# Slice attention and output loop of a graph layer: column norms, block-diagonal head outputs, 512-column matmuls

### Which function is being tuned?

```python
slice_token = einsum('bhnc,bhng->bhgc', fx_mid, slice_weights) / (slice_norm[..., None] + 1e-05)
q, k, v = slice_token @ W_q, slice_token @ W_k, slice_token @ W_v
attn = softmax(einsum('bhgc,bhkc->bhgk', q, k) * SCALE)
out_slice = einsum('bhgk,bhkc->bhgc', attn, v)
out_x = einsum('bhgc,bhng->bhnc', out_slice, slice_weights)        # over 50000 rows
return x + merge_heads(out_x) @ W_out + b_out
```

### What does the change do?

The serial stage is rewritten. The norms are read as columns: four matmuls with one column turn the norm row into a 128 x 4 tile, the reciprocal acts on that, and four matmuls with a broadcast column spread it again. Some copies go to ScalarE. Every step has its own count on a semaphore, and VectorE no longer waits for each of its own steps. The values are kept in blocks with zeros beside them, so that the head outputs of two heads come out stacked on 128 partitions, and the product with W_out has four matmuls instead of eight. M is split in two halves of two chunks, and the low part of the first group of wT is made ahead of that.

In the output loop ML and MH lie side by side in one tile of 512 columns. wTH is multiplied by both in one matmul; wTL by MH alone, into the second half of the bank. VectorE adds the two halves and x1 in two operations. A tile takes a whole bank.

```diff
-                pe.matmul(bank[0][:, :], pick_last[:, :], zt[:, 1, :], start=True, stop=True).then_inc(tp, 1)
+                for c in range(HC):
+                    last = pe.matmul(bank[0][:, c:c + 1], zt[:, 1, c * P:(c + 1) * P], last_row[:, :],
+                                     start=True, stop=True)
...
+                for h in range(HEADS // 2):
+                    tokens(h)
+                pe.wait_ge(by_vector, V["norm_r"])
+                for c in range(HC):
+                    last = pe.matmul(bank[2][0:HD, c * P:(c + 1) * P], norm_r[:, c:c + 1].to_broadcast([P, HD]),
+                                     ident[:, :], start=True, stop=True)
...
                 for h in range(HEADS):
-                    last = pe.matmul(bank[1][0:HD, hs(h)], val[:, hs(h)], attT[:, hs(h)], start=True, stop=True)
...
-                for h in range(HEADS):
-                    last = pe.matmul(bank[2 + h // 2][:, (h % 2) * D:(h % 2 + 1) * D],
-                                     oT[:, (h // 2) * P:(h // 2 + 1) * P], wo[:, h, :], start=True, stop=True)
+                    last = pe.matmul(bank[2][:, hs(h)], val[:, h // 2, h % 2].rearrange("p a d -> p (a d)"),
+                                     attT[:, hs(h)], start=True, stop=True)
...
+                for c in range(HC):
+                    last = pe.matmul(bank[6 + c // 2][:, (c % 2) * D:(c % 2 + 1) * D], o2[:, c, :], wo[:, c, :],
+                                     start=True, stop=True)
...
-                                to = bank[2 * r + q][:, t * D:(t + 1) * D]
+                                to = bank[2 * (2 * r + q) + t]
...
-                                    pe.matmul(to, wTH[:, r, at], ML[:, k, :], start=(k == 0), stop=False)
-                                    pe.matmul(to, wTL[:, r, at], MH[:, k, :], start=False, stop=False)
-                                    last = pe.matmul(to, wTH[:, r, at], MH[:, k, :], start=False,
+                                    pe.matmul(to[:, :], wTH[:, r, at], MLH[:, k, :], start=(k == 0), stop=False)
+                                    last = pe.matmul(to[:, D:2 * D], wTL[:, r, at], MLH[:, k, D:2 * D], start=False,
                                                      stop=(k == HC - 1))
...
-                            v.tensor_tensor(res[:, r, q * 2 * D:(q + 1) * 2 * D], bank[2 * r + q][:, :],
-                                            x1g[:, x_slot, q * 2 * D:(q + 1) * 2 * D], ALU.add).then_inc(added, 1)
+                            sums, pair = res[:, r, q * 2 * D:(q + 1) * 2 * D], banks[2 * r + q]
+                            v.tensor_tensor(by_tile(sums), pair[:, :, D:2 * D],
+                                            by_tile(x1g[:, x_slot, q * 2 * D:(q + 1) * 2 * D]),
+                                            ALU.add).then_inc(half_added, 1)
+                            v.wait_ge(half_added, 2 * g + q + 1)
+                            v.tensor_tensor(by_tile(sums), pair[:, :, 0:D], by_tile(sums), ALU.add).then_inc(added, 1)
...
+                v.wait_ge(by_tensor, T["o"])
+                v.tensor_copy(o2[:, :, :].rearrange("p c g -> p (c g)"), bank[2][:, :]).then_inc(by_vector, 1)
+                low_part(0, 0)
+                for i in range(2):
+                    two = slice(2 * i, 2 * i + 2)
+                    v.wait_ge(by_tensor, T[f"M{i}"])
+                    v.tensor_tensor(M[:, two, :], by_tile(bank[6 + i][:, :]),
+                                    bo_part[:, :].unsqueeze(1).to_broadcast([P, 2, D]), ALU.add).then_inc(by_vector, 1)
...
             def _(act):
-                act.wait_ge(tv, 9)
-                act.activation(att[:, :], att[:, :], ACT.Exp, scale=SCALE).then_inc(ta, 1)
+                act.activation(zt[:, 0, :], bank[6][:, :], ACT.Copy).then_inc(by_scalar, 1)
+                act.wait_ge(by_tensor, T["norm_spread"])
+                act.activation(norm_b[:, :], bank[2][0:HD, :], ACT.Copy).then_inc(by_scalar, 1)
+                act.wait_ge(by_tensor, T["k"])
+                act.activation(kT[:, :], bank[4][0:HD, :], ACT.Copy).then_inc(by_scalar, 1)
+                act.wait_ge(by_vector, V["att_shift"])
+                act.activation(att[:, :], att[:, :], ACT.Exp, scale=SCALE).then_inc(by_scalar, 1)
```

More of the change, by code:

```diff
@@ L129, in build @@
         wv = sb("wv", [HD, HD])
-        wo = sb("wo", [HD, HEADS, D])
-        pick_last = sb("pick_last", [P, P])
+        wo = sb("wo", [P, HC, D])
         last_row = sb("last_row", [P, 1])
@@ L314, in _ @@
                 act.dma_start(wv[:, :], W_v).then_inc(small, 16)
-                act.dma_start(wo[:, :, :], W_out.rearrange("(h d) n -> d h n", d=HD)).then_inc(small, 16)
+                act.dma_start(wo[:, :, :], W_out.rearrange("(k p) n -> p k n", p=P)).then_inc(small, 16)
                 for q in range(4):
@@ L367, in _ @@
                 pool.memset(ident[:, :], 0.0).then_inc(consts, 1)
-                pool.memset(pick_last[:, :], 0.0).then_inc(consts, 1)
                 pool.memset(last_row[:, :], 0.0).then_inc(consts, 1)
@@ L374, in _ @@
                 pool.memset(hot[0:1, P - 1:P], 1.0).then_inc(consts, 1)
-                pool.wait_ge(consts, 8)
+                pool.wait_ge(consts, 7)
                 pool.affine_select(out=ident[:, :], in_=ident[:, :], compare_op=ALU.not_equal, fill=1.0,
                                    base=0, pattern=[[-1, P]], channel_multiplier=1).then_inc(selected, 1)
-                pool.affine_select(out=pick_last[:, :], in_=pick_last[:, :], compare_op=ALU.not_equal, fill=1.0,
-                                   base=1 - P, pattern=[[0, P]], channel_multiplier=1).then_inc(selected, 1)
                 pool.affine_select(out=last_row[:, :], in_=last_row[:, :], compare_op=ALU.not_equal, fill=1.0,
@@ L508, in _ @@
                         v.tensor_copy(rank_i[:, :], rank_f[:, :]).then_inc(ranked, 1)
-                v.wait_ge(selected, 3)
+                v.wait_ge(selected, 2)
                 v.wait_ge(order_done, 1)
@@ L629, in _ @@
             def _(pe):
-                pe.wait_ge(selected, 3)
+                pe.wait_ge(selected, 2)
                 pe.wait_ge(raw_rows, 1)
@@ L1135, in _ @@
                 run_steps(pe, PAIRS, LAG, U, 2, step)
-        MH = sb("MH", [P, HC, D], F32R)
-        ML = sb("ML", [P, HC, D], F32R)
+        MLH = sb("MLH", [P, HC, 2 * D], F32R)
         with ExitStack() as stage:
             zt = sb("zt", [P, KC, HG], stack=stage)
-            norm_b = sb("norm_b", [P, HG], stack=stage)
-            norm_r = sb("norm_r", [P, HG], stack=stage)
+            norm_c = sb("norm_c", [P, HC], stack=stage)
+            norm_r = sb("norm_r", [P, HC], stack=stage)
+            norm_b = sb("norm_b", [HD, HG], stack=stage)
             tokT = sb("tokT", [HD, HG], stack=stage)
@@ L1146, in build @@
             kT = sb("kT", [HD, HG], stack=stage)
-            val = sb("val", [HD, HG], stack=stage)
+            val = sb("val", [HD, HC, 2, 2, HD], stack=stage)
             amax = sb("amax", [HD, HEADS], stack=stage)
@@ L1153, in build @@
             attT = sb("attT", [HD, HG], stack=stage)
-            oT = sb("oT", [HD, HG], stack=stage)
+            o2 = sb("o2", [P, HC, P], stack=stage)
             M = sb("M", [P, HC, D], stack=stage)
-            tv = sem("tokens_vector")
-            tp = sem("tokens_tensor")
-            ta = sem("tokens_scalar")
             wTg = sb("wTg", [P, SLOTS2, TILES * HG], stack=stage)
@@ L1164, in build, with steps_of @@
             res = sb("res", [P, 2, TILES * D], stack=stage)
+            cleared = sem("attention_cleared")
+            by_tensor = sem("attention_tensor_steps")
+            by_vector = sem("attention_vector_steps")
+            by_scalar = sem("attention_scalar_steps")
+            def steps_of(names):
+                return {name: i + 1 for i, name in enumerate(names.split())}
+            T = steps_of("norm_turned norm_spread tokens q k val scores att_turned o M0 M1")
+            V = steps_of("zt1 norm_c norm_r tokT qT val_even val_odd amax att_shift asum arec attn attT o2 M0 MH0 ML0 M1 MH1 ML1")
+            S = steps_of("zt0 norm_b kT att_exp")
             w_in = [sem(f"w_in{i}") for i in range(SLOTS2)]
@@ L1169, in build @@
             mixed = sem("w_M_done")
+            half_added = sem("res_half_ready")
             added = sem("res_ready")
@@ L1180, in by_head, with by_tile, of_parity, _ @@
                 return ap.rearrange("p (h g) -> p h g", h=HEADS)
+            def by_tile(ap):
+                return ap.rearrange("p (t d) -> p t d", d=D)
+            def of_parity(ap, odd):
+                return ap.rearrange("p (c a d) -> p c a d", c=HC, a=2)[:, :, odd, :]
+            @block.gpsimd
+            def _(pool):
+                pool.memset(val[:, :, 0, 1, :], 0.0).then_inc(cleared, 1)
+                pool.memset(val[:, :, 1, 0, :], 0.0).then_inc(cleared, 1)
             @block.tensor
             def _(pe):
-                pe.wait_ge(tv, 1)
```

(101 more changed lines are left out.)

### What did one profiled run look like?

How to read it: one execution, slowest core, us unless ns; L and a number is a source line. 1 busy time by engine, 2 the same in 40 slices (tenths; PEclk the granted TensorE clock), 3 DMA queues, 4 the chain that set the end, 5 groups by cost and what they waited for, 6 DMA issues and landing times. The chain is left out here.

```text
span 2705.9 us, 58289 instructions
## 1 busy us (share of the span) xinstructions
PE 2569.5 (95%) x16355; PEld 2267.3 (84%) x16355; DVE 2200.6 (81%) x4679; ACT 1871.1 (69%) x3632; POOL 1912.4 (71%) x1652
## 2 busy tenths in 40 slices
PE   4888859999999999999999999999999799999999
PEld 3666648888888888888888888888887599999999
DVE  3666659999999999999999999999997466666665
ACT  1455558888888888889888988898887133333332
POOL 2887849999999999999999999999999000000000
PEclk9999989999999999999999999999999699999999
DMA  6994233344344434443443344344432499999996
GB/s 227 342 350 154 85 120 144 146 155 155 143 152 155 151 144 147 155 152 143 155 155 145 144 153 155 145 149 155 154 139 93 187 366 374 377 365 375 373 372 257
DMA packets 152837, 541.61 MB, mean 200 GB/s; under 512 B 18579, under 2 KB 20544, under 8 KB 152788
## 3 DMA queue, kind: packets, MB, share of 16 engines
q1 hardware_dynamic: 140576, 514.70, 50.5%
q0 software_dynamic: 9408, 24.25, 2.9%
q10 hardware_dynamic: 2804, 2.07, 0.3%
HBM read 272.84 MB, written 269.57 MB: 200 GB/s over the span
## 5 line engine op out<-in xcount | busy, mean ns | idle before, releaser
L872 POOL TENSOR_TENSOR wL<-w,wH 128x1024 fp32r<-128x1024 f32 x196 | 471.7, 2407 | 2.8 <-ACT wH L1010 2.7
L1307 ACT ACTIVATE wTH<-wTg 128x2048 fp32r<-128x2048 f32 x98 | 187.8, 1918 | 379.1 <-PE banks L1229 379.1
L1227 PE MATMUL banks<-ML,wTH 128*128 128x256 f32 x1568 | 439.8, 280 | 7.9 <-DVE wTL L1284 7.9
L1228 PE MATMUL banks<-MH,wTL 128*128 128x256 f32 x1568 | 439.5, 280 | 0.0
L1229 PE MATMUL banks<-MH,wTH 128*128 128x256 f32 x1568 | 439.5, 280 | 0.0
L887 POOL TENSOR_TENSOR w<-e,erec 128x1024 f32<-128x1024 f32 x196 | 374.9, 1913 | 0.4 <-DVE erec L967 0.4
L1060 PE MATMUL banks<-CL,yTH 128*128 128x512 f32 x784 | 325.1, 415 | 4.1 <-DVE yTL L972 4.0
L1078 PE MATMUL banks<-wL,yH 128*128 128x512 f32 (+1 forms) x784 | 327.6, 418 | 1.4 <-POOL wL L872 1.4
L1284 DVE TENSOR_TENSOR wTL<-wTg,wTH 128x2048 fp32r<-128x2048 f32 x98 | 224.5, 2292 | 121.6 <-ACT wTH L1307 121.6
L1080 PE MATMUL banks<-wH,yL 128*128 128x512 f32 (+1 forms) x784 | 313.1, 399 | 0.0
L1082 PE MATMUL banks<-wH,yH 128*128 128x512 f32 (+1 forms) x784 | 310.7, 396 | 0.0
(11 more groups left out here) (201 smaller groups left out, 7223.7 us busy)
## 6 DMA issues: line engine op xcount, KB each, us to landing
wT_s<-wT SPq DMA_DIRECT2D x196, 512.0 KB, 3.3
wTg<-wT_s SPq DMA_DIRECT2D x98, 1024.0 KB, 7.2
nbr<-fill SPq DMA_DIRECT2D x98, 512.0 KB
ns<-nbr SPq DMA_DIRECT2D x98, 512.0 KB, 4.9
x_s<-x SPq DMA_DIRECT2D x98, 512.0 KB, 2.7
x1g<-x_s SPq DMA_DIRECT2D x98, 512.0 KB, 8.8
xs<-in_x SPq DMA_DIRECT2D x97, 512.0 KB, 4.0
out_x<-res SPq DMA_DIRECT2D x97, 512.0 KB, 5.7
```

The source lines that it names most:

```text
L872: pool.tensor_tensor(wL[:, r2, :], w[:, r2, :], wH[:, r2, :].bitcast(F32), ALU.subtract).then_inc(wL_ready, 1)
L1227: pe.matmul(to, wTH[:, r, at], ML[:, k, :], start=(k == 0), stop=False)
L1228: pe.matmul(to, wTL[:, r, at], MH[:, k, :], start=False, stop=False)
```

### How fast was the old version?

| what | value |
|---|---|
| median of 3 runs | 2708.41 us (2707.51 to 2712.44) |
| profiled execution, own time | 2707.89 us |
| its span | 2705.9 us |
| PE, DVE, ACT busy over the span | 2569.5, 2200.6, 1871.1 us |
| serial stage: first token copy to first matmul of the output loop | 2107.51 to 2147.29 us |
| mean granted TensorE clock of the span | 0.986 |

### What was predicted before the run?

TensorE was taken to set the output loop's pace, with the gain in the serial stage: 2.2 + 0.5 + 9.3 + 3, less about 1, gives 14 us. Forecast 2694.5 us, range 2683 to 2706.

### What happened to the run time?

The edit saved 0.61% of the run time.

The kernel takes 2694.22 us (median of 4 runs, 2692.6 to 2695.84) against 2710.43 us (4 runs, 2707.51 to 2714.91): ratio 0.9939, interval 0.9921 to 0.9956. The traced execution took 2692.96 us with a span of 2691.1 us. One execution of the kernel before, in a later series, fell into a much slower state (5363 us); the ratios leave it out.

A forecast was written before the change was run, and what follows sets the result against it.

The forecast's parts named there:

- longer last additions: After the output loop's last matmul: VectorE's additions take longer, costing about 1 us of the summed gain.
- That TensorE loads a third fewer weights buys little, because the loads already hide behind the columns.: Output loop: as many columns as before, so a chunk takes 0.350 us instead of 0.352, about 3 us over 1568 chunks.
- The end of the serial stage: From output product to the loop's first matmul: 15.14 us shrinks by 9.3 us, with 8 passes for 16 and overlapped low part.
- The gap before the scores: Serial stage: copies run beside the value matmuls, so the 2.26 us wait before the score matmuls goes; about 2.2 us saved.
- The column norms: Serial stage: a long reciprocal goes, two groups of small matmuls around the token sums come; about 0.5 us saved.
- VectorE and DMA, the two ways in which the loop might have been held: Output loop: VectorE about 4.95 us a group fits, but at 5.9 loses 26 us; DMA at 0.99 leaves little room.

### Why the prediction came out, and which step of it failed

The forecast was 2694.5 us and the time 2694.2 us. The forecast gain of 14 us was the sum of 2.2 us for copies taken out of the way of the score matmuls, 0.5 for the column norms, 9.3 for the end of the serial stage and 3 for the output loop, less 1 for its longer last additions. The direction and the rough size held. That the two times agree to 0.3 us is luck: the kernel before took 2708.4 us when the forecast was made and 2710.4 in the comparison, so the gain was 16.2 us, and in a later series it was 22.3 us (2713.5 to 2691.2). The shares of the gain did not come out as forecast.

**The main cause, as the single changes size it, is the new output loop; the serial stage is the smaller one.** The new loop has two matmuls to a chunk, of 512 and 256 columns, where the old one has three of 256; a chunk is one of the loop's 1568 pieces, and its time below comes from the count of matmuls in 300 us of a trace. With the whole old loop put back and the new serial stage kept, the kernel took 2706.55 us, 15.3 us above the 2691.23 us of the full change, measured on the same chip in another series. Against the kernel before, the ratios are 0.9975 and 0.9919: of 2712 us the new serial stage alone gave 6.8 (interval 3.8 to 9.8) and the new loop the other 15. With only the end of the serial stage put back the kernel took 2699.74 us, 5.4 us above the changed kernel with fewer x1 loads in the same series, which fits. The traces of the two compared kernels show it the other way round: the serial stage went from 39.8 us to 25.3, the loop only from 558.6 to 556.7. The kernel with the new serial stage and the old loop shows where the two accounts part: its serial stage was short as well (29.2 us), but the same loop instructions took 571.5 us.

**The step that failed: "That TensorE loads a third fewer weights buys little, because the loads already hide behind the columns."** The loop was forecast to give 3 less 1 us, and the single change gave 15. The forecast took the old loop's pace of 0.352 us per chunk, read from one trace, for a fixed cost of 768 columns. The new loop's pace was forecast right, 0.350 us against 0.349 measured, and between the two compared traces the step held: 0.3517 to 0.3494 us is 3.6 us. But the old instructions ran at 0.3517 us in two traces of the kernel before and at 0.3597 us in both kernels that had the new serial stage and three 256-column matmuls. The 8 ns between them are 12.5 us over 1568 chunks; from 0.3597 to 0.3497 it is 15.7 us, which is what the single change showed.

Why the same instructions had two paces stays open. In the traces the pace went with the kernel: four traces with the new loop gave 0.3494 to 0.3497 us, two with the old column norms before it 0.3462 and 0.3464, two of the kernel before 0.3517, and the two kernels with the old loop behind the new serial stage 0.3597. No kernel was traced at two paces. But the two traces of before were of its quick executions (2707.9 and 2708.9 us in a spread of 2706.6 to 2719.0), and the one of the new serial stage with the whole old loop was the slowest of ten, so a pace that varies by execution is not excluded. The kernels with the old loop spread over 10 to 12 us between executions, those with the new loop over 3 to 7 us, with fewer executions each. The mean granted clock of an execution does not explain the spread of the kernel before (2706.8 and 2717.6 us, both at 0.982); in the kernel with the whole old loop it goes with the time (2702.3 us at 0.992, 2712.3 at 0.982). Nor do the runs separate fewer weight loads from fewer matmuls, as both went from three to two a chunk, and with the old norms the same loop instructions ran 5 us faster, so part of the 15 us may not belong to the loop's instructions at all.

A warning stood in the profile: in the old loop the weight loads had no gap (busy in 300.00 of 300 us; each is recorded at 188 ns, and they start 117 ns apart), as little as the matmuls; in the new one they are busy for 261.6 us. The Trainium skill, in TensorE: Matmul & The Clock Gate, section Back-to-back issue gap, says that in a stream of load and matmul pairs the spacing is set by both together. The runs here are consistent with it, without proving it: at the same 768 columns the kernels with three loads a chunk took 0.3517 or 0.3597 us, those with two 0.346 to 0.350. Perfetto Trace Analysis of the Trainium skill, section Identifying the Most-Contended Engine, advises judging TensorE's headroom by its floating-point work and the busy share of its weight loads rather than by the busy share of its matmuls; here the share of the loads was the one of the two busy shares that moved.

**The end of the serial stage: right, but for a cost just ahead of it.** The forecast was 9.3 us, from the product with W_out to the loop's first matmul; 15.14 us became 5.88 (9.3 us). With this part put back the piece took 15.04 us and the kernel 2699.74 us, 5.4 us above the one with the new serial stage and fewer x1 loads (2694.31 us) on the same chip. The sum had no term for the head outputs: with zeros beside the values they took 3.66 us instead of 1.98, so that the whole is worth 7.5 us in the chain.

**The gap before the scores: right.** The forecast was 2.2 us, as the score matmuls no longer wait for copies on VectorE; the 2.26 us of waiting are gone. From the q product to the end of the scores the first trace after shows 3.8 us less: about 2.2 us from the change and the rest from a clock of 2.4 GHz instead of 1.2 in part of the piece.

**The column norms: nothing that can be measured.** The forecast of 0.5 us looked too small in the first trace (8.39 us to 5.53 up to the q product), but the granted clock (as a share of 2.4 GHz) was 0.50 to 0.66 ahead of the q product before and 1.00 after. In the other traces with the new norms the piece took 7.1 to 8.6 us, in those with the old ones 6.8 to 8.4. With the old norms put back the kernel took 2689.1 us beside 2691.2 us. The long reciprocal (3.36 us on VectorE) is gone, but its place is taken by matmuls whose time doubles when the clock halves (the spreading of the norms took 0.88 us at 1.00 and 1.71 at 0.50).

**VectorE and DMA, the two ways in which the loop might have been held: neither held it.** VectorE came to 4.96 us per group of 512 rows as forecast (4.95), under the 5.59 us of TensorE. The last additions behind the last matmul took 1.4 us instead of 0.7, so they cost 0.7 us of the 1 us forecast. With three quarters of the x1 loads left out after the sixth group the rate fell from 375 to 305 GB/s and the time stayed at 2694.31 us. This shows that DMA does not hold the loop at this pace; how much faster a loop it could feed was not tried.

### What carries over to other kernels?

When two streams of an engine are both without a gap, as matmuls and weight loads were here, price a change to either by a run and not by the pace of one trace; a second trace and the spread of the times help to tell whether that pace is fixed. In a short serial stage at a varying clock, compare pieces only at the same granted clock, or put the piece back alone. A DMA share of 0.99, with loads six groups ahead, did not mean here that DMA set the pace: cut the bytes to see.

### What did the runs show of the hardware?

- The pace of one loop with the same instructions differed by kernel, evenly over the loop (573 or 574 matmuls in each 100 us of the first trace after): 0.3462 and 0.3464 us per chunk in the runs with the old norms, 0.3494 to 0.3497 in the others of the new loop; 0.3517 or 0.3597 with the old loop. All had a granted clock of 1.00. The cause is open.
- In the serial stage the same 16 score matmuls took 0.97 us at 2.4 GHz and 1.98 at 1.2. TensorE fell to 1.2 GHz after stretches with waits, and when it fell differed between executions by some 20 us: at 2097 us in the first trace of before (busy for 10.60 of the 12.00 us ahead), during the softmax at about 2120 us in the first of after (busy for 1.08 of 5.60 us).
- Values widened from 64 to 128 columns with zeros took the head-output matmuls from 1.98 to 3.66 us at the same clock of 0.50, with the same number of moving columns.
